# Inverse deviations, mixes and residual sums of two blocks at a time in a Mamba and expert layer

### Which function is being tuned?

```python
# x: 2 x 2048 tokens of 128 numbers
x = layernorm(x + mamba(x, W_in, conv_w, W_x, W_delta, b_delta, A_log, D, W_out))
# the last product of mamba is  y @ W_out
logits = x @ gate_w.T                         # 8 experts
topk_w, topk_i = top_k(softmax(logits), 2)    # two experts for each token
y = sum over experts e of comb[:, e] * swiglu(x, w1[e], w2[e], w3[e])   # hidden width 352
x = layernorm(x + y + swiglu(x, sw1, sw2, sw3))
```

### What was edited?

POOL makes the inverse deviations of two blocks in one pair of instructions, over 128 x 8 numbers in place of 128 x 4, before block 0 and in blocks 0, 2 and 4; it waits until the statistics of both blocks are there. PE does two mixes in the blocks 0, 2 and 4 and none in 1, 3 and 5. DVE sums blocks 0 and 1 before the first layer norm; then it sums block n + 2 at the start of an even block n, and block n + 3 after `layer_norm(n + 1)` in the same block.

```diff
-            def inverse_deviation(n):
-                pool.wait_ge(var_ready, n + 1)
-                own.settle(g.tensor_tensor(vare[:, n % 2], bag[:, n % 2, :, 1], lnc[:, 1], ALU.add))
-                g.tensor_tensor(rstd[:, n % 2], vare[:, n % 2], lnc[:, 0], ALU.pow).then_inc(rstd_ready, 1)
-
-            inverse_deviation(0)
-            inverse_deviation(1)
+            def over_pair(m):
+                return lnc[:, m].unsqueeze(1).to_broadcast([P, 2, TPB])
+
+            def inverse_deviations(n):
+                pool.wait_ge(var_ready, n + 2)
+                own.settle(g.tensor_tensor(vare[:], bag[:, :, :, 1], over_pair(1), ALU.add))
+                g.tensor_tensor(rstd[:], vare[:], over_pair(0), ALU.pow).then_inc(rstd_ready, 2)
+
+            inverse_deviations(0)
             for n in range(NBLK):
                 pool.wait_ge(slot_ready, n + 1)
                 for j in range(TPB):
                     scatter_x(n, 0, j)
-                if n + 2 < NBLK:
-                    inverse_deviation(n + 2)
+                if n % 2 == 0 and n + 2 < NBLK:
+                    inverse_deviations(n + 2)
...
             for n in range(NBLK):
                 turn_x1(n)
-                if n + 2 < NBLK:
-                    pe.wait_ge(res_ready, n + 1)
-                    mix(n + 2)
+                if n % 2 == 0 and n + 2 < NBLK:
+                    for ahead in (n + 2, n + 3):
+                        pe.wait_ge(res_ready, ahead - 1)
+                        mix(ahead)
                 gate(n)
...
             residual(0)
+            residual(1)
             layer_norm(0)
             for n in range(NBLK):
-                if n + 1 < NBLK:
-                    residual(n + 1)
+                if n % 2 == 0 and n + 2 < NBLK:
+                    residual(n + 2)
                 if n >= 2:
                     shared_acc(n - 2)
...
                 top_two(n)
                 if n + 1 < NBLK:
                     layer_norm(n + 1)
+                if n % 2 == 0 and n + 3 < NBLK:
+                    residual(n + 3)
                 shared_gated(n)
                 slots(n)
```

### Where does the old version spend its time?

One profiled execution on the slowest core, in us unless ns is written; L12 is line 12 of the kernel. 1 busy time (PEld: TensorE's weight loads), 2 busy tenths in 40 slices (PEclk: granted clock), 3 DMA queues, 4 the chain that ended last, 5 costly groups with the idle time before them and its releaser, 6 DMA issues.

```text
span 402.7 us, 6635 instructions
## 1 busy us (share of the span) xinstructions
PE 319.8 (79%) x1745; PEld 244.0 (61%) x1745; DVE 249.7 (62%) x805; ACT 142.1 (35%) x307; POOL 169.5 (42%) x223
## 2 busy tenths in 40 slices
PE   1999999766999899975699999999999999930000
PEld 1454434444866576543599999999999999920000
DVE  1033899666687767673367676666767676713771
ACT  2344893124222112231033333333333333313773
POOL 3000000023777776774034443444443444423982
PEclk9999999999699776885599999999999999985555
DMA  7502000250111134122211211121221222117542
GB/s 214 121 0 107 0 0 1 87 204 21 48 46 40 48 100 132 45 84 61 53 47 53 66 54 56 54 67 54 62 59 55 60 57 54 41 38 228 164 130 78
DMA packets 40236, 29.07 MB, mean 72 GB/s; under 512 B 5612, under 2 KB 37751, under 8 KB 40080
## 3 DMA queue, kind: packets, MB, share of 16 engines
q1 hardware_dynamic: 35888, 20.26, 18.0%
q0 software_dynamic: 4320, 8.43, 6.3%
HBM read 17.62 MB, written 11.51 MB: 72 GB/s over the span
## 4 chain that ended last, share of the span: by engine, by line
PE 63%; DVE 13%; POOL 8%; issue 5%; ACT 4%; DMA 3%; DVEq 1%; SPq 1%; POOLq 0%; ACTq 0%
PE ps L906 14%; PE ps L731 11%; PE ps L898 7%; PE ps L890 6%; PE ps L891 6%; PE ps L892 6%; POOL xs_rows L489 5%; PE ps L859 2%; PE ps L841 2%; PE ps L858 2%; PE ps L884 2%; PE ps L816 2%; DMA alog<-in_L_attn_A_log_dram 1%; DVE bst L1151 1%; PE ps L833 1%
## 5 line engine op out<-in xcount | busy, mean ns | idle before, releaser
L513 POOL DMA_INDIRECT y_rows<-scratch x71 | 69.5, 978 | 102.5 <-ACT scratch L660 101.6
L489 POOL DMA_INDIRECT xs_rows<-x1k,slot x64 | 62.5, 977 | 29.7 <-issue 18.3
L906 PE MATMUL ps<-y_all,scratch 128*128 (+1 forms) x426 | 66.4, 292 | 0.8 <-DVE scratch L1307 0.8
L906 PEld LDWEIGHTS ps<-y_all,scratch 128*128 128x128 f32 (+1 forms) x426 | 53.5, 192 | 10.5 <-issue 2.0
L1306 DVE COPY scratch<-ps 128x256 f32<-128x256 f32 x71 | 30.1, 424 | 46.3 <-PE ps L898 46.3
L654 ACT ACTIVATE scratch<-ps 128x352 f32<-128x352 f32 x71 | 33.0, 464 | 61.9 <-PE ps L892 61.9
L890 PE MATMUL ps<-w13l,xgT 128*128 x142 | 52.6, 370 | 0.0
L731 PE MATMUL ps<-xT,wk 128*128 128x512 f32 x96 | 44.4, 613 | 4.7 <-DVE xT L951 4.7
L892 PE MATMUL ps<-w13h,xgT 128*128 x142 | 46.4, 327 | 0.0
L891 PE MATMUL ps<-w13h,xgT 128*128 x142 | 46.4, 327 | 0.0
L660 ACT COPY scratch<-ps 128x128 f32<-128x128 f32 x71 | 18.9, 266 | 59.7 <-PE ps L906 59.7
(11 more groups left out here) (174 smaller groups left out, 509.7 us busy)
## 6 DMA issues: line engine op xcount, KB each, us to landing
scratch<-xs_rows SPq DMA_DIRECT2D x71, 64.5 KB, 1.9
y_all<-y_rows SPq DMA_DIRECT2D x16, 256.0 KB, 3.7
scratch<-in_L_ffn_w_dram SPq DMA_DIRECT2D x2, 1408.0 KB, 7.8
xin_all<-in_L_attn_x_dram SPq DMA_DIRECT2D x4, 512.0 KB, 7.8
out_dram<-y_all SPq DMA_DIRECT2D x8, 256.0 KB, 2.2
y_rows<-scratch POOLq DMA_INDIRECT x71
t_wide<-bc_rows SPq DMA_DIRECT2D x1, 1024.0 KB, 4.6
xs_rows<-x1k,slot POOLq DMA_INDIRECT x64, 2.4
```

The costliest lines, as they stand in the source:

```text
L489: g.indirect_dma_start(xs_rows, bass.IndirectOffsetOnAxis(ap=slot[:, n, k, j:j + 1].bitcast(U32), axis=0), x1k[:, k, n * TPB + j], None).t ...
L513: g.indirect_dma_start(y_rows, bass.IndirectOffsetOnAxis(ap=xg[:, k, DM:ROW].bitcast(U32), axis=0), yo[:, k % 4], None, bounds_check=K * T ...
L906: last = t.matmul(ps[:, 4 + n % 2, 0:DM], ehT[0:w, c], w2s[0:w, ds(expert, 1), c, :].rearrange("p a n -> p (a n)"), start=(c == 0), stop=( ...
```

### How long did it take before?

| what | value |
| --- | --- |
| time, median of 3 executions | 405.65 us (404.48 to 406.35) |
| the profiled execution: its time, its span | 404.48 us, 402.7 us |
| mean granted TensorE clock | 0.882 |
| PE, DVE, POOL, ACT busy, whole span | 79%, 62%, 42%, 35% |
| the stage of the change | from about 77 us to 191 us of the span |
| PE busy from 125.40 to 167.80 us | 39.34 of 42.40 us at a granted clock of 0.76 |
| scatters `xs_rows<-x1k,slot` (L489) | 64, 62.5 us busy, 977 ns each |
| chain that ended last, 78 to 200 us | POOL L489 16.1%, issue 8.8%, PE L859 7.8%, PE L841 7.8%, PE L858 7.4% |

### What did the forecast say?

Three engines were taken as nearly balanced, the chain running through TensorE from 125 us. The first scatter moves from 96.0 to about 100.7, TensorE and VectorE end at about 195: +4 us, so 409.5 us, between 404.5 and 415.

### What happened to the run time?

Slower: a run takes 0.89% more time than it did.

| kernel | median | executions | ratio to before | 95% interval |
| --- | --- | --- | --- | --- |
| before | 407.27 us | 12 | | |
| changed | 410.14 us (408.64 to 412.89) | 12 | 1.0089 | 1.0053 to 1.0125 |
| changed, on a second chip (before there 405.86 us) | 409.3 us (408.62 to 411.05) | 6 | 1.0186 | 1.0125 to 1.0247 |

By these ratios the change makes the kernel slower, by 0.5 to 1.3% on the first chip and by 1.3 to 2.5% on the second. The ratios leave out executions more than 1.5% above the fastest of the same kernel, which on the second chip are 10 of the 17 of the kernel before and none of the changed kernel, so a ratio can lie above the quotient of the medians of all executions (1.007 on the first chip, 1.008 on the second).

A forecast was written before the change was run, and what follows sets the result against it.

The forecast's parts named there:

- The first term: Before the first layer norm: VectorE sums a second block, 2.0 us from start to end, +2.3 us with the wait.
- The second term: In block 0 on TensorE: two mixes of 1.95 us stand before the gate where one stood, +2 us.
- The third term: In block 0 on VectorE: the other residual stands before the slots, partly in a wait for ScalarE, +1 us.
- The loop of two blocks: Later even blocks: GpSimd needs their slots before making the next pair; 22.9 us for two blocks becomes about 23.6.
- The strongest way to the other side: Scatter stage: three saved pairs, late start caught up in TensorE's waits, steadier clock; about 403.5 us; over 0.5% faster given 0.16.

The follow-up runs named there:

- the filled kernel: The changed kernel with 32 more matmuls on TensorE before the turn of block 0's tiles, in its wait for the first layer norm; 409.47 us, ratio 1.0193.

### Why was the prediction right?

The prediction was 409.5 us, slower by about 4 us, because the first scatters would start later and GpSimd and TensorE would carry that to the end of the stage. Measured were 410.14 us and a ratio of 1.0089 (1.0053 to 1.0125). The direction and the place of the loss were right. That the sum came so near is in part luck: the first scatter came 5.6 and 8.4 us late in the two traces, where 4.7 were forecast, for reasons of the clock that were in no term, and in the first trace, the one of 8.4, the stage gave back 3.2 us behind it that no term had either.

**The main cause is the changed start of the scatter stage.** On one chip the changed kernel took 409.3 us, and the same kernel with only its start put back (single inverse deviations for blocks 0 and 1, the first layer norm before block 1's sum, one mix and not two between TensorE's turn of block 0's tiles and that block's gate, the other ahead of the turn) took 402.8 us, with all later pairs, double mixes and double sums kept. On another chip that kernel took 1.0007 of the kernel before (0.9971 to 1.0044). In the changed kernel's two traces the first scatter comes 27.85 and 25.09 us after the stage's first matmul, in the kernel before 19.47. Not all of the 6.5 us between the two kernels need be that delay: in the one trace of each, 3.8 us of the difference stand at the first scatter and 5.0 behind it, at a lower clock of TensorE (below). The first part is not a pure delay of the order either: the trace with the start put back had its own low clock in the first mixes, where 48 matmuls took 8.54 us and on the other chip 5.62.

**The first term, block 1's sum ahead of the first layer norm, was forecast at 2.3 us and measured 2.60, but its reason was only half right.** With the early sum and single inverse deviations, on the kernel before, the turn of block 0 came 0.27 us later than before; with the early sum and the pair, 2.60. The sum hides beside GpSimd's work on block 0. It is the pairing that brings the delay: one instruction over both blocks waits for the later one's statistics, and takes 1.67 us in place of 1.04.

**The second term, the second mix before the first gate, was forecast at 2 us and measured 1.6 at full clock:** turn to gate took 4.01 us in the trace in which TensorE was kept busy before, 2.38 in the kernel before.

**The third term, 1 us for the other sum before block 0's slots, was wrong.** From the first gate to the first scatter the changed kernel took 9.96 us, the kernel before 10.07: the whole sum fits into VectorE's wait for ScalarE, which was 2.59 us and is 0.68. The dependences together are 4.1 us (2.60 and 1.63, less 0.11). The forecast moved the first scatter by 4.7 us, though its three terms (2.3, 2 and 1) add up to 5.3.

**TensorE's clock was not in the sum.** The 32 matmuls of the first two mixes stand before anything that the change touches. They took 5.26 us in the first trace of the changed kernel, at a granted clock of 0.71, and 3.84 us in the second, at 1.00; this puts the turn of block 0 1.5 us later in the first, which is chance. After the 5.62 us in which TensorE now waits, the clock was 0.50 in both: the turn took 1.09 us against 0.63, and turn to gate took 6.80 and 5.51 us, against 4.01 at full clock. With these terms the delays come out: in the second trace the dependences' 4.1 us and the 1.5 by which turn to gate was longer than at full clock make the 5.6 us; in the first 4.1, 2.8 by the same measure, and the 1.5 of chance make the 8.4.

**The loop of two blocks was forecast to grow from 22.9 to 23.6 us.** GpSimd's pairs start at 110.01, 133.83 and 156.81 us, which is 23.8 and 23.0; in the trace on the other chip it was 23.2 and 26.2, the last with the low clock told of below. GpSimd was forecast to end near 190 us, with TensorE and VectorE at about 195; its last scatter ended at 195.3 and VectorE's low parts at 196.9. GpSimd's part is late by about what its first scatter is later than forecast (104.99 against 100.7).

**What the prediction missed is a gain in the last blocks.** It had TensorE's work stay the same. The work does, but its place changes: the last mix and sum now stand in block 4 and no longer in block 5. From block 4's slots to block 7's the windows show (before, then changed; after the stretch and its length stand the busy us of PE, PEld, DVE, ACT and POOL with their counts, then the granted clock, the DMA share and GB/s):

```profile
141.10:176.50 35.40, 33.47 (x128) 22.52 (x128) 23.64 (x91) 10.35 (x16) 26.29 (x29) 0.73 0.30 88
```

```profile
151.40:182.50 31.10, 29.07 (x110) 18.12 (x110) 20.46 (x72) 10.35 (x16) 24.37 (x24) 0.77 0.15 47
```

TensorE is busy for nearly all of both stretches, and the changed kernel has 110 rows of matmuls there in place of 128. The mix that is gone from there took 3.41 us at a granted clock of 0.50; the rest of the 4.3 us is argued to go with the clock, 0.77 against 0.73. So 4.3 us come back where TensorE bounds the stage, while from block 0's slots to block 4's, where GpSimd's scatters set most of the pace, it took 46.7 us against 45.4. In this trace the stretch from first scatter to loads is 92.02 us against 95.22, and with the start put back it was 92.29 and 91.70.

**The stage can lose more than that again, in the blocks ahead.** In the changed kernel's trace on the other chip the stretch from first scatter to loads took 96.67 us. From block 4's slots to block 7's it was still short, 32.8 us, but from block 0's slots to block 4's it took 49.6 us at a granted clock of 0.81, where the first trace has 0.90. Its loads came 7.1 us late, in the first trace 5.2; the times show 0.9 and 1.9%, which is 3.6 and 7.6 us of the medians of before. All eight traces with the new order in the later blocks (the changed kernel's and those of its variants) took 30.5 to 32.9 us from block 4's slots to block 7's, against 35.4 in the three with the old order: the gain in the last blocks is in every trace. From block 0's slots to block 4's four of the eight took 46.4 to 46.8 us at 0.90, the other four 48.8 to 49.6 at 0.81 to 0.83. All three in which the first layer norm stood ahead of block 1's sum are among the four at 0.90; of the five with block 1's sum first, only one is. So the changed start may cost time by the clock as well as by its delay. With so few traces this is not shown, and why the clock falls there was not tried.

**The strongest way to the other side,** 403.5 us by the saved pairs and a steadier clock, did not come: three pairs among the scatters cost 5.9 us (3 times 1.96), six single ones 7.6 (6 times 1.26), so they save 1.7 us. With single inverse deviations in the changed kernel the ratio was 1.0120 (1.0064 to 1.0176), neither better nor worse than the changed kernel by more than the runs are uncertain; in its trace the landing of the last scatter and not VectorE released the next stage. Nor was TensorE's clock steadier: its mean was 0.880 and 0.873 in the two traces, before 0.882.

**Open:** the early sum and the first pair alone, on the kernel before, took 1.0214 (1.0150 to 1.0279), more than the whole change on the first chip, while its trace shows only 3.7 us; six executions, of which the profiled one was the fastest. On the chip of that run the changed kernel took 405.75 us (400.73 to 410.40) with the mixes of blocks 2 and 3 moved ahead of the turn of block 0, and 402.05 us (400.07 to 404.97) with the whole start put back; the ranges overlap, so that the early sum and the first pair cost time by themselves is likely and not shown. The runs that kept one half of the start were too uncertain to split the loss by time (1.0106, 0.9945 to 1.0267, with the double mix kept and the rest of the start put back); the split above rests on single traces. Whether the joined later blocks by themselves gain or lose is open too: 1.0007 (0.9971 to 1.0044) on one chip and 1.0046 (0.9998 to 1.0093) on another, where the median was 3.1 us below that of the kernel before.

### What carries over to other kernels?

Before two small instructions are joined, ask what the first result was released by: a joined one waits for the later input, and at the start of a pipeline nothing hides that wait. A late start of a stage that one saturated engine paces can be paid in full (with the early sum and the first pair alone, 3.74 us at the first scatter and 3.73 at the stage's end), so if steps are joined at all, start the pipeline with single ones and join from the second round on. Here that took away the loss, but the times show no gain from the joining either. Moving work from the blocks that one engine bounds into blocks that another paces can shorten the stage even if the amount of work stays the same (35.4 us became 30.5 to 32.9 for the last blocks), but read it in more than one trace when the clock changes between them, and look at the blocks that took the work over.

### What did the runs show of the hardware?

GpSimd's power over 128 x 8 numbers took 1.67 us, over 128 x 4 it took 1.04: about 0.16 us for each further number of a partition and some 0.4 beside (an estimate worked out from the two). The addition took 0.20 us for either size.

TensorE's granted clock varies between executions at one and the same place of the code: the 32 matmuls of the first two mixes took 3.84 us at a granted clock of 1.00 and 5.26 us at 0.71 in the two traces of the changed kernel, which are of two chips. On a single chip, and with the same instructions ahead of them, they took 3.84 us at 1.00 in one kernel and 6.67 us at 0.55 in another. The Trainium skill, "TensorE: Matmul & The Clock Gate", section "What's actually happening", says that the clock's level depends on how busy the engine has lately been and that the same kernel can see it change at another place from run to run; these traces agree with the second. The Trainium skill, same page, section "Loop structure matters more than you think", has it that a long wait between matmuls makes the next ones slow. The turn at 1.09 us behind a wait of 5.62 (granted clock 0.50), and at 0.60 where the wait was filled (1.00), agrees. But the time didn't follow: the filled kernel took 409.47 us against 409.3, with the filling matmuls running 1.36 us over the wait.
